# Self- and cross-attention as one pipeline of 32 chunks, with norms, transpositions and query products per sequence

**Profiler page.** One profiled execution on the slowest core, in us unless ns is written; L12 is line 12 of the kernel. 1 busy time (PEld: TensorE's weight loads), 2 busy tenths in 40 slices (PEclk: granted clock), 3 DMA queues, 4 the chain that ended last, 5 costly groups with the idle time before them and its releaser, 6 DMA issues.

```text
span 1773.2 us, 38032 instructions
## 1 busy us (share of the span) xinstructions
PE 1541.8 (87%) x15424; PEld 1195.1 (67%) x15424; DVE 1302.6 (73%) x2856; ACT 684.2 (39%) x1381; POOL 652.3 (37%) x914
## 2 busy tenths in 40 slices
PE   6779979899889989899898998899898998989463
PEld 4556768667776668676686766866777766867352
DVE  4542779768786788867798597867888677985495
ACT  3443434435234343434343352353534343442100
POOL 8410743218420455207432083303552065320150
PEclk9889989999789998899898997899978998989656
DMA  6000022000310013100220003100031002200040
GB/s 212 1 1 21 1 77 77 13 16 1 100 54 12 16 29 93 34 12 16 68 67 25 22 1 96 58 12 16 4 111 40 12 16 59 76 20 18 27 126 6
DMA packets 28323, 73.85 MB, mean 42 GB/s; under 512 B 3288, under 2 KB 14584, under 8 KB 27768
## 3 DMA queue, kind: packets, MB, share of 16 engines
q1 hardware_dynamic: 28152, 71.42, 13.5%
HBM read 64.73 MB, written 2.75 MB: 38 GB/s over the span
## 4 chain that ended last, share of the span: by engine, by line
PE 63%; DVE 22%; issue 6%; ACT 5%; POOL 4%; DMA 1%; POOLq 0%; SPq 0%; DVEq 0%; ACTq 0%
PE ps L498 56%; PE ps L542 5%; DVE Pq L1016 3%; DVE mx L1019 2%; PE ps L503 2%; DVE stats L985 2%; DVE hit L1292 1%; DVE scratch L1268 1%; DVE xs L997 1%; POOL rs_x L873 1%; DVE xs L998 1%; DVE xs L1001 1%; DVE rden L1030 1%; POOL Pq L908 1%; POOL KM L881 1%
## 5 line engine op out<-in xcount | busy, mean ns | idle before, releaser
L498 PE MATMUL ps<-pt,VM 96*128 96x128 f32 (+1 forms) x2048 | 270.1, 276 | 2.0 <-issue 2.0
L934 POOL TENSOR_TENSOR scratch<-scratch 128x160 f32<-128x160 f32 x256 | 159.5, 641 | 286.9 <-DVE scratch L1201 285.5
L498 PEld LDWEIGHTS ps<-tab,hit 80*128 80x128 bf16 x7680 | 216.1, 100 | 64.2 <-DVE hit L1292 24.2
L498 PE MATMUL ps<-KM,qT 128*128 128x308 f32 (+1 forms) x512 | 244.2, 569 | 11.3 <-ACT cT L727 6.5
L498 PEld LDWEIGHTS ps<-w_proj,hT 128*128 128x128 f32 x2048 | 236.9, 192 | 23.4 <-issue 23.4
L498 PEld LDWEIGHTS ps<-pt,VM 96*128 96x128 f32 (+1 forms) x2048 | 248.2, 192 | 4.8 <-issue 1.9
L498 PE MATMUL ps<-tab,hit 80*128 80x32 bf16 x7680 | 219.1, 182 | 35.0 <-DVE hit L1292 21.4
L881 POOL TENSOR_TENSOR KM<-kT,early 128x512 f32<-128x512 f32 (+1 forms) x256 | 230.6, 910 | 44.0 <-PE ps L498 37.8
L498 PE MATMUL ps<-xT,w_fc 128*128 128x512 f32 x512 | 239.4, 608 | 6.0 <-ACT hT L789 6.0
L789 ACT ACTIVATE hT<-ps 128x512 f32<-128x512 f32 x256 | 152.1, 597 | 237.2 <-PE ps L498 237.1
L498 PE MATMUL ps<-w_proj,hT 128*128 128x128 f32 x2048 | 237.7, 275 | 0.0
(11 more groups left out here) (159 smaller groups left out, 2091.8 us busy)
## 6 DMA issues: line engine op xcount, KB each, us to landing
hit<-u_rows SPq DMA_DIRECT2D x128, 400.0 KB, 3.6
tab<-tab SPq DMA_DIRECT2D x8, 480.0 KB, 3.8
xin<-in_x_dram SPq DMA_DIRECT2D x8, 256.0 KB, 3.3
w_fc<-in_L_ffn_fc_w_dram SPq DMA_DIRECT2D x1, 2048.0 KB, 17.8
out_dram<-xs SPq DMA_DIRECT2D x16, 128.0 KB, 1.9
late<-in_late_dram SPq DMA_DIRECT2D x1, 1453.0 KB, 11.1
ctxin<-in_ctx_dram SPq DMA_DIRECT2D x8, 154.0 KB
hT<-in_mask_BxS_if_dram SPq DMA_DIRECT2D x1, 1232.0 KB, 13.1
```

Of the source, the lines that this page charges most:

```text
L498: return pe.matmul(o, lhsT, rhs, start=start, stop=stop)
L934: pool.tensor_tensor(kvs[:, h % HH, 2 * p:2 * p + 2, :, :].rearrange("q b n e -> q (b n) e"), gwt[:, k % 4, :, :, 0, :].rearrange("q b n e ...
```

**Old kernel.**

| | before |
|---|---|
| time, median of 3 runs | 1776.39 us (1776.16 to 1777.23) |
| profiled execution: its own time, its span | 1774.85 us, 1773.2 us |
| TensorE matmul busy | 1541.8 us, 87% |
| VectorE busy | 1302.6 us, 73% |
| ScalarE busy | 684.2 us, 39% |
| GpSimd busy | 652.3 us, 37% |
| mean granted TensorE clock | 0.904 of full |
| chain that ended last | PE 63%, DVE 22%, issue 6%, ACT 5%, POOL 4% |

**Task.**

```python
x = _layernorm(x + _L0_attn_ref(x, ...))      # causal softmax attention with ALiBi, temperature
x = _layernorm(x + _L0_xattn_ref(x, ctx_1024, ctx_1024, ...))   # softmax attention over 77 keys
x = _layernorm(x + _L0_ffn_ref(x, ...))       # 8 experts, 2 chosen, exact gelu
x = _layernorm(x + _L1_attn_ref(x, ...))      # linear attention, elu + 1
x = _layernorm(x + _L1_xattn_ref(ctx_1024, ctx_1024, x, ...))   # 5 sampled positions per head and query
x = _layernorm(x + _L1_ffn_ref(x, ...))       # relu squared, 5 spiking steps
```

**Modification.** The two pipelines `a1` and `a2` become one, `a`, of 32 chunks and 38 steps. Each sequence's self-attention output is normalised on its own, transposed (`x1T`) and multiplied by the query weights (`q2T`) within the pipeline, one and two steps before its cross-attention chunks begin; the products of the context (`k2T`, `v2`) are taken in steps 8 and 10 and have buffers of their own. These products go through bank 2, with the transposed probabilities and `y`. VectorE reads `y` from its bank itself; ScalarE copied it to `yo` before. Two of the four transpositions ahead of the experts are issued before the last steps. The next group's input is loaded from step 20 on. Every engine has a new order of half `y`.

```diff
-NATT = NCHUNK + 6
+NALL = 2 * NCHUNK
+NATT = NALL + 6
 LAST = NATT - 1
+NOUT = 2 * B
...
+def later(i, n):
+    return (i - n) // NCH if i >= n and (i - n) % NCH == 0 and i < n + NCHUNK else None
...
-    for s in (1, 2):
-        if s == 2:
-            for name, bank in ("k2T", 1), ("v2", 3), (("xT", 1), 0), ("q2T", 1):
-                banks.product(name, bank)
-        for i in range(NATT):
-            if output_of(i) is not None:
-                banks.product(("y", s, output_of(i)), 2)
-            if i < NCHUNK:
-                banks.product(("S", s, i), i % 2)
-            if 4 <= i < NCHUNK + 4:
-                banks.product(("PT", s, i - 4), 2)
-        for b in range(B):
-            banks.product(("PV", s, b), 3)
+    for i in range(NATT):
+        if i < NALL:
+            banks.product(("S", i), i % 2)
+        if i in (8, 10):
+            banks.product("k2T" if i == 8 else "v2", 2)
+        if later(i, 14) is not None:
+            banks.product(("x1T", later(i, 14)), 2)
+        if later(i, 15) is not None:
+            banks.product(("q2T", later(i, 15)), 2)
+        if 4 <= i < NALL + 4:
+            banks.product(("PT", i - 4), 2)
+        if output_of(i) is not None:
+            banks.product(("y", output_of(i)), 2)
+    for j in range(NOUT):
+        banks.product(("PV", j), 3)
...
-    steps = ["load", "xT0", "prep1"] + [("a1", i) for i in range(NATT)]
-    steps += ["kv2", "xT1", "prep2"] + [("a2", i) for i in range(NATT)]
+    steps = ["load", "xT0", "prep1"] + [("a", i) for i in range(NATT)]
...
     "pe": {
-        ("a1", 0): ["xT3"], ("a1", 1): ["kv4"], ("a1", 2): ["kvsum"], ("a1", 4): ["nd"], ("a1", 9): ["y4"],
-        ("a1", 13): ["xT4"], ("a1", 16): ["q5", "off"], ("a1", 20): ["uT", ("head", 0)], "xT1": [("head", 1)],
-        "prep2": [("head", 2)], ("a2", 1): [("head", 3), ("head", 4)], ("a2", 2): [("head", 5)], ("a2", 4): [
-           ("head", 6)], ("a2", 8): [("head", 7)], ("a2", 12): [("head", 8)], ("a2", 13): [("head", 9)],
-        ("a2", 16): [("head", 10)], ("a2", 20): [("head", 11), ("head", 12)], ("a2", 21): [("head", 13)], "xT2": [
-           ("head", 14)], "gate_shares": [("tab", 0), ("head", 15)], ("m", 0): [("head", 16)], ("m", 4): ["c5T"],
-        ("m", 5): [("tab", 1), "y5"], ("m", 7): ["xT5"], ("m", 8): ["h6"], ("m", 9): ["y6"],
...
+        "prep1": ["xT3"], ("a", 0): ["kv4"], ("a", 2): ["kvsum"], ("a", 4): ["nd"], ("a", 8): ["y4"], ("a", 11): [
+           "xT4"], ("a", 13): ["q5", "off"], ("a", 15): ["uT"], ("a", 17): [("head", 0)], ("a", 19): [("head", 1)],
+        ("a", 21): [("head", 2)], ("a", 22): [("head", 3)], ("a", 24): [("head", 4)], ("a", 26): [("head", 5)],
+        ("a", 28): [("head", 6)], ("a", 30): [("head", 7)], ("a", 32): [("head", 8)], ("a", 35): [("head", 9)],
+        ("a", 36): [("head", 10)], ("a", 37): [("head", 11), ("head", 12)], "gate_exp": [("head", 13), ("head", 14),
+           ("head", 15)], ("m", 0): [("tab", 0), ("head", 16)], ("m", 4): ["c5T"], ("m", 5): [("tab", 1), "y5"],
+        ("m", 7): ["xT5"], ("m", 9): ["h6"], ("m", 10): ["y6"],
     },
...
     "dve": {
-        "xT0": ["xT3"], ("a1", 2): ["elu"], ("a1", 3): ["kvmask"], ("a1", 5): [("ratio", 0)], ("a1", 8): [
-           ("ratio", 1)], ("a1", 11): ["norm4"], ("a1", 12): ["norm4b"], ("a1", 17): ["scale5", ("place", 0),
-           ("place", 1), ("place", 2)], ("a1", 19): [("place", 3)], ("a1", 21): [("head", 0)], "xT1": [("head", 1),
-           ("head", 2)], ("a2", 1): [("head", 3), ("head", 4)], ("a2", 3): [("head", 5)], ("a2", 5): [("score", 0)],
-        ("a2", 7): [("head", 6)], ("a2", 9): [("head", 7)], ("a2", 11): [("mix", 0)], ("a2", 12): [("head", 8)],
-        ("a2", 14): [("head", 9)], ("a2", 16): [("score", 1)], ("a2", 17): [("head", 10), ("mix", 1), ("head", 11)],
-        ("a2", 20): [("head", 12)], "xT2": [("head", 13), ("head", 14)], "gates": [("head", 15), ("score", 2)],
-        "gate_shares": [("head", 16)], ("m", 0): [("mix", 2), ("score", 3), ("mix", 3)], ("m", 3): [("tab", 0)],
-        ("m", 6): ["norm5", ("tab", 1), "norm5b"], ("m", 7): ["square"], ("m", 9): [("spikes", 0), ("spikes", 1)],
-        ("m", 10): [("spikes", 2), ("spikes", 3)], ("m", 11): [("spikes", 4)], ("m", 13): ["out"],
+        ("a", 1): ["xT3", "elu"], ("a", 3): ["kvmask"], ("a", 5): [("ratio", 0)], ("a", 8): [("ratio", 1)],
+        ("a", 9): ["norm4"], ("a", 11): ["norm4b"], ("a", 14): ["scale5", ("place", 0), ("place", 1)], ("a", 15): [
+           ("place", 2), ("place", 3)], ("a", 18): [("head", 0)], ("a", 20): [("head", 1)], ("a", 21): [("head", 2)],
+        ("a", 23): [("head", 3)], ("a", 26): [("head", 4), ("score", 0), ("head", 5)], ("a", 30): [("head", 6),
+           ("head", 7)], ("a", 32): [("head", 8)], ("a", 33): [("mix", 0), ("score", 1), ("head", 9)], ("a", 36): [
+           ("head", 10), ("head", 11)], ("a", 37): [("head", 12), ("mix", 1)], "xT2": [("head", 13), ("head", 14)],
+        "gates": [("head", 15)], "gate_exp": [("score", 2), ("head", 16), ("mix", 2)], "gate_shares": [("score", 3),
+           ("mix", 3)], ("m", 4): [("tab", 0)], ("m", 5): ["norm5"], ("m", 6): ["norm5b"], ("m", 10): ["square",
+           ("tab", 1), ("spikes", 0)], ("m", 11): [("spikes", 1), ("spikes", 2), ("spikes", 3)], ("m", 14): [
+           ("spikes", 4), "out"],
...
-        yo = sb("yo", [P, B - 1, D])
...
         v = hT[:, 1, NF - 1, :].rearrange("p (b d) -> p b d", b=B)
+        v2 = hT[:, 1, NF - 2, :].rearrange("p (b d) -> p b d", b=B)
+        k2T = hT[:, 1, NF - 3, 0:B * NKEY]
...
-                if step == "load":
+                if (step == "load" and g is START) or (step == ("a", 20) and g[1] + 1 < G):
+                    if step != "load":
+                        g = (0, g[1] + 1)
                     src_x, src_c = group(a["x"], g, P), group(a["ctx_1024"], g, NKEY)
                     sp.wait_ge(inputs_used.sem, inputs_used.at(g, 0))
                     sp.dma_start(xin[:, :, :], src_x).then_inc(x_loaded.sem, 16)
...
-            def attention(g, s, i):
-                nk = (P, NKEY)[s - 1]
-                rows = (P, NKP)[s - 1]
...
+                if i == 8:
+                    if g is START:
+                        pe.wait_ge(late_loaded, 16 * NLOAD[2])
+                    project(g, "k2T", w2_k[:, :], cT[:, :, 1:1 + NKEY])
+                if i == 10:
+                    project_rows(g, "v2", w2_v[:, :], lambda b: cT[:, b, 1:1 + NKP], D, NKP)
+                b = later(i, 14)
                 if b is not None:
-                    pe.wait_ge(o_ready.sem, o_ready.at(g, (s - 1) * B + b + 1))
-                    pe.wait_ge(em(("y", s, b)), bank_free(g, ("y", s, b)))
-                    mm(ap(("y", s, b))[:, 0:D], oT[:, b % 2, :], (w1_o, w2_o)[s - 1][:, :])\
-                        .then_inc(wr(("y", s, b)), 1)
-                if i < NCHUNK:
...
-                if 4 <= i < NCHUNK + 4:
+                    name = ("x1T", b)
+                    pe.wait_ge(ln_ready.sem, ln_ready.at(g, b + 1))
+                    pe.wait_ge(em(name), bank_free(g, name))
+                    pe.transpose(ap(name)[:, 0:P], xs[:, b, :], ident[:, :]).then_inc(wr(name), 1)
+                b = later(i, 15)
+                if b is not None:
+                    pe.wait_ge(em(("x1T", b)), product_read(g, ("x1T", b)))
+                    project(g, ("q2T", b), w2_q[:, :], xT[:, b * P:(b + 1) * P])
...
+                j = output_of(i)
+                if j is not None:
+                    pe.wait_ge(o_ready.sem, o_ready.at(g, j + 1))
+                    pe.wait_ge(em(("y", j)), bank_free(g, ("y", j)))
+                    mm(ap(("y", j))[:, 0:D], oT[:, j % 2, :], (w1_o, w2_o)[j // B][:, :]).then_inc(wr(("y", j)), 1)
+                if i == LAST - 2:
+                    pe.wait_ge(em(("xT", 2)), bank_free(g, ("xT", 2)))
+                    transpose_third(g, 0)
+                    transpose_third(g, 1)
+            def transpose_third(g, b):
+                pe.wait_ge(ln_ready.sem, ln_ready.at(g, B + b + 1))
+                m = pe.transpose(ap(("xT", 2))[:, b * P:(b + 1) * P], xs[:, b, :], ident[:, :])
+                if b == B - 1:
+                    m.then_inc(wr(("xT", 2)), 1)
...
-                elif step == "kv2":
-                    project(g, "k2T", w2_k[:, :], cT[:, :, 1:1 + NKEY])
-                    project_rows(g, "v2", w2_v[:, :], lambda b: cT[:, b, 1:1 + NKP], D, NKP)
-                elif step == "xT1":
-                    pe.wait_ge(ln_ready.sem, ln_ready.at(g, 1))
-                    transpose_x(g, 1, xs)
-                elif step == "prep2":
-                    pe.wait_ge(em(("xT", 1)), product_read(g, ("xT", 1)))
-                    project(g, "q2T", w2_q[:, :], xT[:, :])
-                    pe.wait_ge(em("q2T"), product_read(g, "q2T"))
                 elif step == "xT2":
-                    pe.wait_ge(ln_ready.sem, ln_ready.at(g, 2))
-                    transpose_x(g, 2, xs)
+                    transpose_third(g, 2)
```

(190 more changed lines are left out.)

160 lines of the change are left out of this document (69 added, 91 removed), and 3 rows, old and new, of the table BEHIND.

**Forecast.** TensorE was taken to bound the kernel while fed, with drains behind both attentions. 7 + 5 + 2 - 4 = 10 us a group, 70 for seven, plus 12 for the first, less 10: 1776 - 72 = 1704 us, range 1665 to 1755.

**Outcome.** The kernel now needs 1.5% more time.

| | before | after |
|---|---|---|
| time, median (range; runs) | 1776.81 us (1776.16 to 1779.11; 4) | 1803.01 us (1802.42 to 1806.23; 4) |
| ratio, 95% interval | | 1.0149 (1.0131 to 1.0166) |
| profiled execution, span | 1773.2 us | 1800.8 us |
| mean granted clock | 0.904 | 0.915 |
| first group, from its input's transposition to the next group's | 184.31 - 8.06 = 176.2 us | 182.17 - 8.08 = 174.1 us |

The change made the kernel 1.5% slower. The group that runs alone became 2.1 us shorter, each overlapped one 4.4 us longer.

A forecast was written before the change was run, and what follows sets the result against it.

The forecast's parts named there:

- The first drain: Behind self-attention, 656 to 685 us: removed, as cross-attention's first chunks follow directly; about 7 us idling and 5 us half clock saved.
- The second drain: Behind cross-attention, 718 to 737 us: stays, but 2 us shorter, since two of its four transpositions move ahead of it.
- Eight more turns of bank 2: Four transpositions and four query products share the transposed probabilities' bank; at 0.6 us per earlier turn, about 4 us a group.
- VectorE allows it: From 656 to 737 us VectorE is busy 66.6 of 81 us, so it was taken to permit the saving.
- Seven overlapped groups: Groups interleaved with the second layer of the group before: 10 us saved in each, 70 us in all.
- 12 us in the first group: The group that runs alone waits 4.03 and 4.54 us for its norms and should give 12 us.
- 10 us off for orders that line up badly: Allowance taken from the forecast saving: 10 us for new orders that line up badly somewhere.
- The strongest way to slower: VectorE, 91% busy at 685 to 718 us, reads y; 16 turns stall TensorE 1.5 us each: about 1856 us; slower 0.10.

**Why the prediction was wrong.**

The prediction said 1704 us, 72 us less; the kernel took 1803.01 us against 1776.81, 26 us more.

**The main cause.** Half `y`, the second layer of the group before, is threaded through the attention. VectorE has long blocks there: the norm that closes the first layer and feeds half `y` (2.57 us), a norm of half `y` itself (3.32 us), and the sample positions. In the changed kernel TensorE stands still behind each block on either of two ways. One is the half-`y` product that needs the block and stands right behind it: 28.4 us of waiting for the norms and 14.5 us for the sample rows in the seven overlapped groups. The other is bank 2, the PSUM bank that holds the attention's output product `y` until VectorE comes to read it, and that TensorE needs for its next transposition. Moving five half-`y` steps one attention step back gained nothing (1802.6 us), as the wait for the read of `y` rose from 5.5 to 36.7 us. Letting ScalarE empty `y` early again, as before, gave 1799.3 us, 4 us less and not clear of noise. Both together gave 1775.6 us, ratio 1.0000 (0.9988 to 1.0011): 27 us, as much as the change had lost. An overlapped group fell from 211.8 to 208.5 us by it (207.4 before), about 23 us in all; the rest came in the first group, which has no half `y` beside it and where the clock stayed up. Before the change the second way was closed for all but the last `y` of an attention, and the half-`y` steps stood one step behind their producers or in the drain.

Point by point:

- *The first drain goes, 7 us of idling and 5 us of half clock a group.* The drain is gone: the granted clock is 1.00 from 838 to 936 us of a group that had 0.73 and 0.62 there. But the two terms did not come. TensorE's busy time in an overlapped group is 190.3 us, 190.1 before: without the two gathers that moved, the attention part saved 2.6 us and the experts' part, where the clock is lower now, took 2.8 more. And its time without work rose from 17.5 to 21.5 us, where the forecast terms (7 and 2 off, 4 on) lower it by 5.
- *The second drain shrinks by 2 us.* Right for the first group: from the last product with the values to the gate product it went from 9.3 to 7.6 us (112.9 to 122.3 us, and 111.9 to 119.5 us). In an overlapped group it went from 12.5 to 10.9 us (928.6 to 941.1, and 939.4 to 950.3). But the clock around it fell lower: 0.61 from 936 to 958 us (0.73 before, over 19 us), and an expert product that takes 3.70 us at full clock took 5.24.
- *Eight more turns of bank 2, a wait for ScalarE each, cost 4 us.* The eight cost 8 x 0.455 = 3.6 us in an overlapped group. The prediction left out the two products of the context (`k2T` and `v2`), which take turns too, 1.76 us. All ten are 42.7 us over the run. With these products put last in their steps, in the kernel that has both ways closed, about 24 of the 42.7 us went and the kernel was 9.6 us faster (1775.6 to 1766.0), so more than half of that wait was no loss of its own.
- *VectorE allows it, being busy 66.6 of 81 us.* **This is the step that failed.** A mean over a stretch says nothing of the order within it. VectorE's throughput was not the limit where it was tried: with 3.1 us less of its work a group (24.9 us in all) the kernel took 1798.96 us, at most 4 us less. The time at which it comes to one instruction counted: the order of its work and the way of `y` gave back 27 us, 23 of them in the overlapped groups. Part of its work on half `y` used to run while TensorE was draining; that this drain was slack for both is a reading of the two orders and not shown by a run.
- *Seven overlapped groups, 10 us off each.* Each became 4.4 us longer. Of an overlapped group's 211.8 us the attention part takes 132.8 (134.8 before) and the experts' part 78.9 (72.8): two of the 16 gathers, 1.6 us each, moved from the first to the second, so the attention part gained nothing.
- *12 us in the first group.* The prediction gave no working beyond the two waits of 4.03 and 4.54 us. The group gained 2.1 us. The lengths of all sequences, which VectorE takes once, in a drain before, now stand in step 13: TensorE waited 2.10 + 1.06 us and then ran at half clock. The ten turns took 5.0 us.
- *10 us off for orders that line up badly.* The right worry, but too small: the way of `y` and the places of five steps were worth 27 us together.
- *The strongest way to slower: `y` read by VectorE, 1856 us.* The right coupling but not its form or size. The direct wait was 5.5 us, and it took the moving of the half-`y` steps to bring it out (36.7 us).

What stays open: even with both ways closed the kernel is no faster than before, and with the products of bank 2 put last as well 11 us faster, where 72 were forecast. With both ways closed the attention part of a group takes 129.7 us (134.8 before), of which 3.2 are the two gathers that moved, and the experts' part 78.6 (72.8): what the first part gains the second gives back. The two gathers beside the gate and the lower clock there are seen in the traces and were not tried by themselves. Nor were the five moved steps told apart, or, in the way of `y`, the engine that empties it, its place on TensorE and its place on VectorE.

**What to carry to other kernels.**

A drain can be slack for another stream: before removing one, list what another stream does in it, and where that work will wait. When two streams share in-order engines, a stall behind a long instruction can reach the other engine by several ways; if closing one moves the wait and not the time, close it together with the next one before judging either. Look at who empties a bank that many products share, and put a product's turn where its read passes behind other work, which gave 9.6 us here. And weigh a saved drain over the whole group: here what the clock won in one part was lost to a lower clock in the next.

**What the runs showed of the hardware.**

VectorE's norm of one sequence (128x128, input and output in SBUF) has a median of 0.34 us. Four of them took 3.32 us, 0.83 us each on average, while GpSimd ran without a break (before, in the changed kernel and in the kernel with both ways closed alike). The same four at the end of the changed kernel, where GpSimd has no work from 1768.13 us on, took 1.11 us. VectorE's timeline:

```profile
856.47 3.32 DVE L1044 TENSOR_SCALAR xs<-xb,mv_y,rs_y 128x128 f32<-128x128 f32 x4 [0.47 <-POOL rs_y L914]
...
1768.17 1.11 DVE L1044 TENSOR_SCALAR xs<-xb,mv_y,rs_y 128x128 f32<-128x128 f32 x4 [1.41 <-POOL rs_y L914]
```

GpSimd's timeline beside the first of them:

```profile
856.40 1.04 POOL L925 TENSOR_TENSOR KM<-kT,early 128x512 f32<-128x512 f32 x1
857.40 1.04 POOL L947 TENSOR_TENSOR Pq<-Pq,mx 128x512 f32<-128x512 f32 x1
858.40 1.04 POOL L925 TENSOR_TENSOR KM<-kT,early 128x512 f32<-128x512 f32 x1
```

The Trainium skill, SBUF — State Buffer, section "Who interferes with whom", says that an operation of this kind (`tensor_scalar`) in a two-port mode takes the port pair that VectorE shares with GpSimd, and that the later one of the two blocks fully. The trace agrees in so far as the 3.32 us stand beside three GpSimd operations in a row and the 1.11 us beside none; it does not show who held the ports. So a short instruction of VectorE was a long block beside a busy GpSimd, and that is one of the blocks which TensorE stood behind.
